# A state-space stage on Trainium2: two 64-row products per table row become three 128-row products with a block-diagonal table, and the turn into token rows becomes sixteen 96-row transposes

## What was changed

Both halves of the tokens now go through one product of 128 contraction rows. The weights are the 32 steps of V for one token column, for both halves at once; the moving data is a new table `apart`, block-diagonal: 16 blocks of W for the lower half with the upper rows zero, then 16 with the lower rows zero. ScalarE writes `apart`, two scaled copies for each unit of W, where the scale is 1 or 0 by partition (a two-column constant). The table takes the room of the phase tables, which are through by then. The three groups of 32 tokens go to three column groups of TensorE, so only wanted pieces are computed. The order of the tokens in the halves changes with it, the units are 10, 10, 8 and 4 rows instead of 10, 10, 10 and 2, and the turn into rows is 16 transposes of 96x64, with twelve small copies out instead of four larger ones.

```diff
--- before.py
+++ after.py
@@ -94,14 +94,16 @@
 
     lower = (i % (2 * DK) < DK)
     halves = np.stack([lower, ~lower], axis=1).astype(np.float32)
-    masks = np.concatenate([ident, above, above64, below, below64, order, halves], axis=1)
+    token_halves = np.stack([i < NS, i >= NS], axis=1).astype(np.float32)
+    masks = np.concatenate([ident, above, above64, below, below64, order, halves, token_halves], axis=1)
     return np.ascontiguousarray(rope.astype(np.float32)), np.ascontiguousarray(masks.astype(np.float32))
 
 
 MASKS = P + 2 * (P + 64)
 ORDER = MASKS
 HALVES = ORDER + P
-CONSTS = HALVES + 2
+TOKEN_HALVES = HALVES + 2
+CONSTS = TOKEN_HALVES + 2
 
 
 def lay_out(x, txt, L0_tok_log_dt, L0_tok_B_ri, L0_tok_inv_A_real, L0_tok_A_imag, L0_attn_Wq, L0_attn_Wk, L0_attn_Wv, L0_attn_Wo,
@@ -109,7 +111,7 @@
 
     arr = lambda a: np.asarray(a, dtype=np.float32)
 
-    by_parts = lambda a: arr(a).reshape(GROUPS, 2, STEP, -1).transpose(1, 0, 2, 3).reshape(arr(a).shape)
+    by_parts = lambda a: arr(a).reshape(GROUPS, 2, STEP, -1).transpose(1, 2, 0, 3).reshape(arr(a).shape)
     modes = lambda a: by_parts(a).reshape(2, TAB, NS).transpose(0, 2, 1).reshape(P, TAB)
     log_dt = np.repeat(by_parts(L0_tok_log_dt).reshape(2, 1, TAB), NS, axis=1).reshape(P, TAB)
     parts = lambda a: [modes(a[..., 0]), modes(a[..., 1])]
@@ -161,41 +163,43 @@
 
         NV, NW = HALF + 1, BLOCKS // 2 + 1
         CHV = (slice(0, HALF // 2 + 1), slice(HALF // 2 + 1, NV))
-        fv, fw = sb("ssm_fv", [P, 2, NV, TAB]), sb("ssm_fw", [P, 3, NW, TAB])
-        rv, rw = sb("ssm_rv", [P, NV, TAB]), sb("ssm_rw", [P, NW, TAB])
+        tables = sb("ssm_phases", [P, 3 * NV + 4 * NW, TAB])
+        fv = tables[:, 0:2 * NV, :].rearrange("p (s k) h -> p s k h", s=2)
+        fw = tables[:, 2 * NV:2 * NV + 3 * NW, :].rearrange("p (s k) h -> p s k h", s=3)
+        rv, rw = tables[:, 2 * NV + 3 * NW:3 * NV + 3 * NW, :], tables[:, 3 * NV + 3 * NW:3 * NV + 4 * NW, :]
+
+        apart = tables[:, 0:4 * BLOCKS, :].rearrange("p (q t c) h -> p q t c h", q=2, t=2)
         magv, magw = sb("ssm_magv", [P, STEP, TAB]), sb("ssm_magw", [P, BLOCKS, TAB])
-        V, W = sb("ssm_v", [P, 2, GROUPS, STEP, STEP]), sb("ssm_w", [P, 2, BLOCKS, TAB])
+        V, W = sb("ssm_v", [P, 2, STEP, TAB]), sb("ssm_w", [P, 2, BLOCKS, TAB])
         A, B = sb("ssm_a", [P, 2, NW, TAB]), sb("ssm_b", [P, 2, NW, TAB])
-        IDX = 64
-        KT = sb("ssm_kt", [GROUPS * STEP, IDX, GROUPS, BLOCKS])
-        UNITS = ((0, 10), (10, 20), (20, 30), (30, 32))
-        psK = [[ctx.enter_context(nc.psum_tensor(f"psK{t}{b}", [P, 512], F32)) for b in range(len(UNITS))] for t in range(2)]
-        products = lambda t, b: psK[t][b][0:GROUPS * STEP, 0:(UNITS[b][1] - UNITS[b][0]) * GROUPS * BLOCKS].rearrange("p (r j c) -> p r j c", j=GROUPS, c=BLOCKS)
-        psX = [[psK[t][b][:, 0:BLOCKS // 2 * STEP].rearrange("p (c a) -> p c a", a=STEP) for t in range(2)] for b in range(2)]
+        KT = sb("ssm_kt", [GROUPS * STEP, 64, BLOCKS])
+        UNITS = ((0, 10), (10, 20), (20, 28), (28, 32))
+        psK = [ctx.enter_context(nc.psum_tensor(f"psK{b}", [P, HALF, 2, BLOCKS], F32)) for b in range(len(UNITS))]
+        BANKS, of_bank = 4, BLOCKS // 4
+        psX = [ctx.enter_context(nc.psum_tensor(f"psXK{i}", [P, of_bank, GROUPS, STEP], F32)) for i in range(BANKS)]
 
         s_raw, s_coefs, s_quarter, s_dve = sem("s_ssm_rates_in"), sem("s_ssm_coefs_in"), sem("s_quarter"), sem("s_ssm_dve")
         s_ex, s_rate, s_arate, s_exp, s_turns, s_blocks = (sem(n) for n in ("s_decay", "s_rate", "s_log_decay", "s_small_exp", "s_turns", "s_block_turns"))
         s_magv, s_magw, s_xv, s_rv, s_wv, s_av, s_sv = (sem(n) for n in ("s_mag_v", "s_mag_w", "s_steps_v", "s_rounded_v", "s_wrapped_v", "s_abs_v", "s_sines_v"))
         s_xw, s_rw, s_ww, s_aw, s_sw = (sem(n) for n in ("s_steps_w", "s_rounded_w", "s_wrapped_w", "s_abs_w", "s_sines_w"))
-        s_coefph, s_coefsin, s_v, s_w = sem("s_coef_phase"), sem("s_coef_sines"), sem("s_v_ready"), sem("s_w_ready")
+        s_coefph, s_coefsin, s_v, s_w, s_apart = sem("s_coef_phase"), sem("s_coef_sines"), sem("s_v_ready"), sem("s_w_ready"), sem("s_w_halves_apart")
         s_kmm, s_kact, s_kdve, s_kturn, s_kx = (sem(n) for n in ("s_k_ready", "s_k_copied_act", "s_k_copied_dve", "s_k_turned", "s_k_rows"))
 
+        own_half = consts[:, TOKEN_HALVES:TOKEN_HALVES + 2]
+        BY_ACT, BY_DVE = (0, 1), (2, 3)
         CLOCK, EARLY = 2, 24
         sine_table = sb("sine_table", [P, 1])
-        BY_ACT = ((0, 0), (1, 0), (0, 1), (1, 1), (0, 2), (0, 3))
-        BY_DVE = ((1, 2), (1, 3))
         block = ctx.enter_context(nc.Block())
 
-        def rows_in(t, b):
+        def rows_in(b):
 
             r0, r1 = UNITS[b]
-            return KT[:, t * STEP + r0:t * STEP + r1], products(t, b)
-
-        def tokens_out(half, tile):
-
-            rows = P if tile == 0 else IDX
-            cols = slice(half * D // 2, (half + 1) * D // 2)
-            return X[0:rows, tile, cols].rearrange("p (c a) -> p c a", a=STEP), psX[half][tile][0:rows]
+            return KT.rearrange("p (t r) c -> p r t c", t=2)[:, r0:r1], psK[b][0:GROUPS * STEP, 0:r1 - r0]
+
+        def tokens_out(b):
+
+            cols = slice(b * of_bank * STEP, (b + 1) * of_bank * STEP)
+            return [(X[p0:p0 + 64, t, cols].rearrange("p (c a) -> p c a", a=STEP), psX[b][0:64, :, j, :]) for j, (p0, t) in enumerate(((0, 0), (64, 0), (0, 1)))]
 
         @block.sync
         def _(sp):
@@ -265,13 +269,23 @@
                 c = BLOCKS // 2 + e if e < BLOCKS // 2 else BLOCKS - 1 - e
                 go(magw[:, e, :], S["ARA"], ACT.Exp, scale=float(STEP * c)).then_inc(s_magw, 1)
 
-            for t, b in BY_ACT:
-                act.wait_ge(s_kmm, 2 * b + t + 1)
-                to, of = rows_in(t, b)
-                nc.scalar.copy(to, of).then_inc(s_kact, 1)
-            for half in range(2):
-                act.wait_ge(s_kturn, half + 1)
-                nc.scalar.copy(*tokens_out(half, 0)).then_inc(s_kx, 1)
+            act.wait_ge(env["s_consts"], 16)
+            for n, (r0, r1) in enumerate(UNITS):
+                h = slice(r0 * GROUPS, r1 * GROUPS)
+                act.wait_ge(s_w, 3 * (n + 1))
+                for t in range(2):
+                    go(apart[:, :, t, :, h], W[:, :, :, h], ACT.Copy, scale=own_half[:, t:t + 1]).then_inc(s_apart, 1)
+
+            def rows_out(b):
+                act.wait_ge(s_kmm, b + 1)
+                nc.scalar.copy(*rows_in(b)).then_inc(s_kact, 1)
+
+            for b in BY_ACT:
+                rows_out(b)
+            for b in (0, 1):
+                act.wait_ge(s_kturn, b + 1)
+                for dst, src in tokens_out(b):
+                    nc.scalar.copy(dst, src).then_inc(s_kx, 1)
 
         @block.vector
         def _(dve):
@@ -425,13 +439,11 @@
             tt(S["Q"][:, 1, :], S["PQ"][:, 1, :], S["QX"][:, 0, :], ALU.add)
 
             near, far = slice(0, HALF), slice(HALF, STEP)
-            table = lambda n, e: V[:, n, :, e, :].rearrange("p j e r -> p e j r")
-            by_group = lambda a: a.rearrange("p e (j r) -> p e j r", j=GROUPS)
             COS, SIN = 0, 1
             for n in (COS, SIN):
                 dve.wait_ge(s_sv, n + 1)
                 dve.wait_ge(s_magv, HALF)
-                nc.vector.tensor_tensor(table(n, near), by_group(fv[:, n, 0:HALF, :]), by_group(magv[:, near, :]), ALU.mult).then_inc(s_v, 1)
+                nc.vector.tensor_tensor(V[:, n, near, :], fv[:, n, 0:HALF, :], magv[:, near, :], ALU.mult).then_inc(s_v, 1)
             flat = lambda a: a.rearrange("p s k h -> p (s k) h")
             by = lambda j: spread(S["Q"][:, j], 1, 2 * NW)
             dve.wait_ge(s_sw, 3)
@@ -439,64 +451,59 @@
             tt(flat(A[:, :, :, :]), flat(fw[:, 0:2]), by(0), ALU.mult)
             products = tt(flat(B[:, :, :, :]), flat(fw[:, 1:3]), by(1), ALU.mult)
             dve.wait_ge(s_magv, STEP)
-            nc.vector.tensor_tensor(table(COS, far), by_group(fv[:, COS, 1:NV, :]), by_group(magv[:, far, :]), ALU.mult).then_inc(s_v, 1)
-            for j in range(GROUPS):
-                nc.vector.scalar_tensor_tensor(out=table(SIN, far)[:, :, j], in0=by_group(fv[:, SIN, 1:NV, :])[:, :, j], scalar=-1.0,
-                                               in1=by_group(magv[:, far, :])[:, :, j], op0=ALU.mult, op1=ALU.mult).then_inc(s_v, 1)
+            nc.vector.tensor_tensor(V[:, COS, far, :], fv[:, COS, 1:NV, :], magv[:, far, :], ALU.mult).then_inc(s_v, 1)
+            nc.vector.scalar_tensor_tensor(out=V[:, SIN, far, :], in0=fv[:, SIN, 1:NV, :], scalar=-1.0, in1=magv[:, far, :], op0=ALU.mult, op1=ALU.mult).then_inc(s_v, 1)
 
             up, down = slice(0, BLOCKS // 2), slice(BLOCKS // 2, BLOCKS)
             ch.wait(products)
             for r0, r1 in UNITS:
-                pairs_at = lambda a, c: a[:, :, c, :].rearrange("p s c (j r) -> p s (c j) r", j=GROUPS)[:, :, :, r0:r1]
```

(62 more changed lines are left out.)

## The computation

```python
def tok(log_dt, B_ri, inv_A_real, A_imag, C_ri, L):      # H = 192 tokens, N = 64 modes, L = 512
    dt = exp(log_dt)
    A = -exp(inv_A_real) + 1j * A_imag
    C = (B_ri as complex) * (C_ri as complex)
    dtA = A * dt[:, None]
    C = C * (exp(dtA) - 1.0) / A
    V = exp(dtA[:, :, None] * arange(L))
    return 2.0 * einsum('chn,hnl->chl', C, V).real
h = concatenate([tok(...), txt], axis=1)
h = h + attention(layernorm(h))
h = h + feed_forward(layernorm(h))
```

## The kernel as it stood

| | us |
|---|---|
| median of 3 runs | 191.55 (191.09 to 192.19) |
| the profiled execution's own time | 191.56 |
| its span on the slowest core (core 5) | 190.1 |
| TensorE busy | 142.9 (75%) |
| VectorE busy | 120.0 (63%) |
| ScalarE busy | 112.3 (59%) |
| GpSimd busy | 45.5 (24%) |
| state-space stage, by the timeline | 0 to 63.4 |

### One profiled run, no edit

How to read it: one execution, slowest core, us unless ns; L and a number is a source line. 1 busy time by engine, 2 the same in 40 slices (tenths; PEclk the granted TensorE clock), 3 DMA queues, 4 the chain that set the end, 5 groups by cost and what they waited for, 6 DMA issues and landing times. The chain is left out here.

```text
span 190.1 us, 3184 instructions; the slowest of 8 cores (187.0 to 190.1 us)
## 1 busy us (share of the span) xinstructions
PE 142.9 (75%) x1132; PEld 91.2 (48%) x1132; DVE 120.0 (63%) x270; ACT 112.3 (59%) x253; POOL 45.5 (24%) x141
## 2 busy tenths in 40 slices
PE   0000000699999989993989999889999899999991
PEld 0000000699998766682545555444434244445661
DVE  2999999970012537760899559585436877997511
ACT  3999993010211158783966489784875645986330
POOL 1000000000000400000116424343230258997800
PEclk9999999999999999886578888888888888888888
DMA  5999980000000199876803433333930000000102
GB/s 113 255 317 286 248 198 17 0 3 0 0 3 3 41 232 320 322 181 116 210 6 116 118 108 111 116 109 86 333 85 0 0 3 0 0 2 0 55 3 83
DMA packets 7743, 19.97 MB, mean 105 GB/s; under 512 B 880, under 2 KB 3888, under 8 KB 7248
## 3 DMA queue, kind: packets, MB, share of 16 engines
q1 hardware_dynamic: 6576, 15.58, 30.2%
q10 hardware_dynamic: 1152, 4.19, 7.6%
HBM read 18.25 MB, written 1.47 MB: 104 GB/s over the span
## 5 line engine op out<-in xcount | busy, mean ns | idle before, releaser
L481 PE MATMUL psK<-ssm_w,ssm_v 64*96 64x48 f32 x256 | 22.0, 358 | 35.0 <-DVE ssm_w L458 35.0
L481 PEld LDWEIGHTS psK<-ssm_w,ssm_v 64*96 64x96 f32 x256 | 21.8, 260 | 35.0 <-issue 35.0
L984 DVE TENSOR_REDUCE mx<-psP 128x2 f32<-128x512 f32 (+2 forms) x40 | 23.1, 605 | 11.9 <-PE psP L811 6.7
L951 ACT ACTIVATE prob<-psS 128x512 f32<-128x512 f32 x32 | 18.7, 605 | 9.3 <-PE psS L838 9.0
L1102 ACT ACTIVATE w_signs<-w_stage 128x1024 bf16<-128x1024 f32 x16 | 16.9, 1058 | 6.2 <-PEq L716 3.2
L1061 POOL TENSOR_SCALAR_AFFINE_SELECT prob<-prob 128x256 f32<-128x256 f32 x32 | 12.9, 407 | 19.8 <-ACT prob L951 19.2
L271 ACT COPY ssm_kt<-psK 96x480 f32<-96x480 f32 (+1 forms) x6 | 2.8, 503 | 24.3 <-PE psK L481 24.3
L1108 ACT ACTIVATE w_stage<-w_stage 128x1024 f32<-128x1024 f32 x16 | 17.0, 1060 | 0.3
L628 POOL MEMSET ln_power<- 128x3 f32 x1 | 0.1, 100 | 62.1 <-POOLq L144 62.1
L709 PE MATMUL psP<-sb_wo,att 128*128 128x512 f32 (+1 forms) x32 | 14.1, 712 | 0.0
L862 PE MATMUL psW<-prob,heads_v 128*32 128x192 f32 (+1 forms) x128 | 10.1, 441 | 0.8 <-POOL prob L1061 0.8
(11 more groups left out here) (212 smaller groups left out, 331.2 us busy)
## 6 DMA issues: line engine op xcount, KB each, us to landing
w_stage<-in_w SPq DMA_DIRECT2D x8, 512.0 KB, 10.1
w_stage<-in_w ACTq DMA_DIRECT2D x8, 512.0 KB, 3.6
heads_q<-in_padding SPq DMA_DIRECT2D x1, 1920.0 KB, 22.6
sb_wq<-in_wq SPq DMA_DIRECT2D x1, 1024.0 KB, 9.3
sb_wo<-in_wo SPq DMA_DIRECT2D x1, 1024.0 KB, 15.6
b_rows<-in_b SPq DMA_DIRECT2D x1, 1024.0 KB, 7.8
rope<-in_rope SPq DMA_DIRECT2D x1, 640.0 KB, 7.8
q_rows<-rope_parts SPq DMA_DIRECT2D x4, 160.0 KB, 2.9
```

The costliest lines, as they stand in the source:

```text
L481: mm = nc.tensor.matmul(products(t, b)[:, r - r0], V[rows, part, :, :, r].rearrange("p j e -> p (j e)"), W[rows, part, :, r::STEP].rearran ...
L951: nc.scalar.activation(prob[:, (g // 2) % 2, i % (2 * GQ), :], o[:, :], ACT.Exp, scale=DK ** -0.5).then_inc(s_exp, 1)
L984: done(nc.vector.tensor_reduce(to, of, AX.X, ALU.max, negate=True), n)
```

## Forecast, written ahead of the run

TensorE alone was taken to bound the kernel where the change acts. Copies, products and turning summed as 2.0 - 7.0 - 1.2, about -6 us; a little taken off for losses gave 186.2 us, range 183.0 to 190.0 us.

## Measured

Run time went down by 5.0%.

The changed kernel takes 181.81 us (181.02 to 182.62) against 191.87 us for the kernel before, a ratio of 0.950 (95% interval 0.941 to 0.958): 10 us faster, nearly twice the 5.4 us that were forecast, and below the forecast's range. In two of the four executions of the changed kernel, the profiled one among them, two of the eight cores got a higher granted clock (0.97 instead of 0.87) and ended some 5 us before the others; the time is the slowest core's and comes out alike in all four, and the ratio is of the other two.

The account below looks back on a forecast made before the run.

Parts of the forecast that it names:

- The products' price: TensorE's table products: 256 records of 86 ns become 384 at 39 ns, 15.0 us instead of 22.0, 7.0 us less.
- The scaled copies: Ahead of the table products: two ScalarE copies of W's first unit add 2.0 us; other units' copies fit beside the products.
- The turning: After the table products: 16 transposes at 158 ns each take 2.5 us, 1.2 us less than before.
- The clock: Later in the kernel: a lower clock was a possible loss, part of the little taken off the summed gain.
- The copies out: At the stage's end: twelve small copies end beside 2.07 us of unused products, costing nothing or up to 0.5 us.
- general allowance of 0.8 us: Taken off the summed gain for the copies and for a lower clock or new waits later in the kernel.
- The rival: Table products: short full-contraction products do not overlap, pace some 65 ns, take 25 us; kernel 195.4 us; slower by over 0.5%: 0.10.

Follow-up runs that it names:

- the changed kernel with a warm-up: The changed kernel with 14 unused float32 products of 128x128 weights and 256 columns added on TensorE ahead of its table products: 181.45 us (181.19 to 182.32).

## Review

### Why the forecast had the direction right and the size wrong

**The main cause.** The 96-column table products were split into products of 32 weight columns, one to each of three column groups, and the busy time of the table products fell from 22.0 to 11.8 us. That is as much as the whole gain of 10 us; the other terms, below, nearly cancel. It took both parts of the change. With the 128-row block-diagonal products alone, 96 weight columns wide, they took 21.8 us and the kernel 194.7, slower than before. With the three column groups alone, on 64-row halves, TensorE was busy for the same 11.8 us, but it stood still for 7.9 us more, waiting for no engine that the profile shows, and the kernel took 188.4. With both it took 181.8. The column groups halve the work of TensorE; the block-diagonal table halves the number of instructions, and with 384 records instead of 768 the standstills are gone. The Trainium skill, "TensorE: Matmul & The Clock Gate", Part 3, says that products of few weight columns whose outputs lie in different groups of 32 partitions run concurrently, with 2.38 times the speed for three at 512 moving columns. The runs here agree in kind: three products of 32 weight and 32 moving columns took 1.85 times less than one of 96 and 96 (11.8 against 21.8 us), which is not the page's comparison, since the unwanted pieces went as well.

**The products' price (mis-sized, the larger miss).** The forecast took 39 ns a record from the 48 small products that turned the result before, the nearest row in size, and so 15.0 us. Measured were 30.7 ns and 11.8 us: 3.2 us too little gain. The row borrowed from has 64 weight columns on 32 rows where the new products have 32 on 128. The count of moving columns, by which the row was chosen, did not matter in the old products: with 16 instead of 48 they still took 21.1 us. So the row was near in a size that was nearly free there. The forecast also read from attention's weighted sums that column groups overlap, since a record lasted 441 ns and cost 79. Products in column groups did overlap here, but such a gap alone is no sign of column groups: the 96-column products in one piece have it too, 347 ns long at a cost of 170. It is only far larger with column groups, 283 ns at a cost of 30.7.

**The scaled copies (right).** Forecast 2.0 us, measured 2.08 for the two, and TensorE started 2.0 us later in the mean of the eight cores. On the profiled core it was 1.5 us, as the whole stretch began sooner there; 0.14 us of that is VectorE writing V's last quarter in one operation instead of three. The other units' copies did fit beside the products.

**The turning (mis-sized, through the clock).** Forecast 2.5 us, from transposes of the next stage, measured 1.3 us from its start to what follows (1.50 us busy), where the 48 small products had taken 3.7. The forecast's figure is what the sixteen transposes take at the low level of the clock: with 64-row halves, where the level stayed low, they took 2.74 us busy and 2.54 from their start to what follows. With the 48 small products put back, the kernel took 183.1 us against 181.45 for the changed kernel with a warm-up on the same chip.

**The clock (named as a loss, and it was a gain).** The forecast took a little off its sum for a lower clock. TensorE's clock has two levels in this stage, 0.50 of full speed (1.2 GHz) and 1.00 (2.4 GHz). The same two unused products at the stage's end took 2.07 us before and 1.05 after, on all cores; the next stage's took 3.76 and 2.02 on the profiled ones. Before, the level stayed low from the table products to the unused ones. With the new products it rises while they run: with fourteen unused products put ahead of them, and 4.1 us of idleness between, the granted clock was 0.50 at 38 to 40 us and 1.00 from 42 us on. It did not speed the products themselves: 77 records in 2 us at 0.50, 76 at 1.00. Nor was the clock what made the old ones slow: with the same fourteen ahead of the old products, these ran their first 2 us at 1.00 and the rest at 0.50 at one pace, 21.98 us as before, and the kernel took 191.4 us. What the level gives is what follows: the transposes in 1.50 us where they took 2.74, and the unused products in half the time. The Trainium skill, "TensorE: Matmul & The Clock Gate", Part 1, has the low level as the default that activity releases; the runs agree for what came after the 128-row products in column groups, and show beside it short products with one pace at both levels. The Trainium skill, the same page, Part 4, says that the high level does not engage for transposes, as they do not count as work of the engine in the same way. No run here shows whether transposes raise the level; once it was high they ran nearly twice as fast at it.

**The copies out (nearly right).** Twelve small copies were to end beside the unused products, or to cost up to 0.5 us. Since those products now take half the time, they end first, and VectorE's copies and statistics end the stage, to 52.67 us against 51.16. From the unused products' start to the next stage it is 2.9 us against 2.4 before: the 0.5 us.

**The sum.** The forecast added up to 6.2 us. The products gave 3.2 us more than it had, the turning 1.2 us more, and the tail 0.5 us less; that makes 10.1 us, and the next stage did begin 10.1 us sooner in the mean of the cores.

**Given back.** The next stage gained 0.7 us more. Then, of 11.2 us gained by the end of the projections on the profiled cores, 1.5 are lost before attention: its wait grows from 3.1 to 4.6 us, on the heads coming back from memory. The forecast had only a general allowance of 0.8 us for that and other losses, which is near the net of the two by luck.

**The rival** (short products that do not overlap, 65 ns each, 195 us) did not come to pass: they cost 30.7 ns. The 194.7 us of the kernel with 96-column products in one piece is close to it by coincidence; those are not short products, and cost 170 ns a record.

**What stays open.** No run had products of 32 weight columns all in one column group, so how much of the gain is their running side by side and how much their being short is argued, not shown. What sets 170 ns for 96 weight columns in 128 rows (86 ns each for two halves) was not settled. The clock's level, the count of moving columns of the old products, and the spread of the weights or of the moving values alone were ruled out as its main cause: each left the products at 20.7 to 22.0 us. That the standstills with 768 records come from the supply of instructions is not shown either, but the traces speak for it: TensorE stood still after record 220 and then after each 128, the queue of instructions moved one packet of 16 KB before each resumption, and with 384 records of 23 ns (weights read as neighbours) there was a standstill again, after record 348.

### What to carry to other kernels

When the wanted part of a product is block-diagonal, put each block of 32 columns into a column group of its own: here it halved TensorE's work, and the unwanted pieces went with it. Watch the number of instructions while doing so: 768 short records brought standstills of some 1.6 us each, and merging two 64-row halves in one 128-row product, worth nothing by itself, was what removed them. Before borrowing a price per record from another row, ask which of its sizes the price hangs on and at which level of the clock it was taken, and count what the next products gain if the level changes.

### What was not expected of the hardware

- The price of short float32 products did not change with the clock: 86 ns a record (64 rows, 96 weight columns, 48 moving; the high level held for their first 2 us only) and 30.7 ns (128 rows, 32 and 32) at the level 0.50 and at 1.00; 96 records of the small turning products took 3.74 us at the low level and nearly all at the high one. Products of 128x128 weights and 256 moving columns took 0.53 us at the high level and 1.03 at the low one.
- Weights read 96 values apart cost 30.7 ns a record, neighbouring ones 23 ns, in column groups of 32. With 96 weight columns in one piece, neighbours instead of values 32 apart gave 81 instead of 86 ns.
- 768 records of 15.5 ns were interrupted after record 220 and then after each 128, for 1.5 to 1.8 us on the profiled core and 1.1 to 2.1 us over all cores.
